# A delta-rule recurrence in chunks of 32 tokens, one head per quarter of TensorE's array, in place of chunks of 64

## What was changed

A chunk becomes 32 tokens, so a tile has eight. Tokens of head h lie in partitions 32h to 32h+31, and each product of the recurrence is made for the four heads on four parts of the array. The levels go from 6 to 5, and the inverse from five doublings (the last a special one, `top_x` and `top_off`) to four. The gram matrices are kept in the other orientation and turned by one transpose on VectorE (`rows_turned`); `ar` is no longer padded with zeros per head; `v`, `g_B`, the keys and the outputs are made in the new layout by more, smaller products. The two scalings of `bk` become one instruction on GpSimd, the four packing copies per level one on ScalarE. The `keep_clock` calls after step 1 go, and all engines' orders are rewritten for eight chunks. Mixes and low-rank projections keep their zero-padded operands.

```diff
-STEPS = 64
+STEPS = 32
...
             def v_(g):
...
-                for k in range(2):
-                    last = mm(FA[:, g * C:(g + 1) * C], xd[:, xd_slot(V_), k, g * L:(g + 1) * L], w["vW"][:, k, :],
-                              start=(k == 0), stop=(k == 1))
+                for j in range(J):
+                    tokens = slice(g * L + j * STEPS, g * L + (j + 1) * STEPS)
+                    for k in range(2):
+                        for h in range(H):
+                            last = mm(FA[quarter(h), (g * J + j) * N:(g * J + j + 1) * N], xd[:, xd_slot(V_), k, tokens],
+                                      w["vW"][:, k, h * N:(h + 1) * N], start=(k == 0), stop=(k == 1))
...
             def gram(l, own):
...
-                for b in range(J):
-                    for g in range(G):
-                        for c in range(2):
-                            j, x = 1 - b, g * 2 + c
-                            s = slice(j * STEPS, (j + 1) * STEPS)
-                            if own:
-                                rhs = right(ar[t][:, :, :, g, c, s].rearrange("p q a t -> p (q a) t"), m)
-                            else:
-                                rhs = right(ar[t][:, :, 0, g, c, s], m)
-                            for k in range(2):
-                                rows = slice(64 * k, 64 * k + 64)
...
-                                last = mm(dst, bk[:, g, c, j, k, :], rhs, start=True, stop=True)
+                for chunk in range(CHUNKS):
+                    g, j, t = place(chunk)
+                    for q in range(2 if own else 1):
+                        for h in range(H):
+                            dst = GB[quarter(h), q * 256:(q + 1) * 256].rearrange("p (k x n) -> p k x n", k=2, n=HALF)[:, :, chunk, :]
+                            last = mm(packed(dst, m), a[half(h), q, g, h // 2, t], left(bk[half(h), :, g, h // 2, t], m),
+                                      start=True, stop=True)
                 last.then_inc(S("g_mm"), 1)
...
-                for k in range(J):
-                    for c in range(2):
-                        last = tr(bank[:, (2 * k + c) * L:(2 * k + c + 1) * L],
-                                  bk[:, g, c, k, :, :].rearrange("p h s -> p (h s)"), ident[:])
...
+                for j in range(J):
+                    for k in range(2):
+                        for h in range(H):
+                            last = mm(KEY_BANKS[g][quarter(h), (2 * j + k) * N:(2 * j + k + 1) * N],
+                                      bk[half(h), k, g, h // 2, j * STEPS:(j + 1) * STEPS], ident[half(h), half(h)],
                                       start=True, stop=True)
...
             def chain_sa(chunk):
                 wait(pe, "p_done", chunk + 1)
                 for h in range(H):
-                    last = mm(CH[o:o + 64, h * N:(h + 1) * N], tinvT[steps["chain"] % 2][o:o + 64, g, h // 2, h % 2, :],
-                              pp[o:o + 64, g, h * N:(h + 1) * N], start=True, stop=True)
+                    last = mm(CH[quarter(h), N:2 * N], tinvt[steps["chain"] % 2][quarter(h), chunk, :], pp[quarter(h), :],
+                              start=True, stop=True)
...
             def chain_inc(chunk):
...
-                    last = mm(CH[r:r + 64, INC + c * N:INC + (c + 1) * N], bkt[:, g, j, c, r:r + 64], z[:, g, 1 - j, h * N:(h + 1) * N],
-                              start=True, stop=True)
+                for k, z in ((1, zv[steps["chain"] % 3]), (0, zs)):
+                    for h in range(H):
+                        last = mm(ps[half(h), 2 + h // 2, INC:INC + N], bkt[steps["chain"] % 2][quarter(h), g, j, k, :],
+                                  z[quarter(h), g, j, :], start=(k == 1), stop=(k == 0), skip_group_check=True)
                 last.then_inc(S("inc_mm"), 1)
```

More of the change, by code:

```diff
@@ L486, in own_g_B @@
                 wait(pe, "hg_done", 1)
-                for g in range(G):
-                    last = mm(DOWN[:, g * C:(g + 1) * C], h_g[:, g * L:(g + 1) * L], w["g_B"][:], start=True, stop=True)
+                for x in range(G * J):
+                    for h in range(H):
+                        last = mm(DOWN[quarter(h), x * N:(x + 1) * N], h_g[:, x * STEPS:(x + 1) * STEPS],
+                                  w["g_B"][:, h * N:(h + 1) * N], start=True, stop=True)
                 last.then_inc(S("gate_mm"), 1)
@@ L494, in diag @@
                 wait(pe, "g_stored", LEVELS)
-                for b in range(J):
[L496 to L502, removed]
+                for chunk in range(CHUNKS):
+                    g, j, t = place(chunk)
+                    for h in range(H):
+                        dst = GB[quarter(h), :].rearrange("p (k x t) -> p k x t", k=2, t=STEPS)[:, :, chunk, :]
+                        last = mm(dst, rr[half(h), g, h // 2, t], bk[half(h), :, g, h // 2, t], start=True, stop=True)
                 last.then_inc(S("diag_mm"), 1)
@@ L507, in bonus_ @@
                 wait(pe, "r_done", 1)
-                for o in range(0, 128, 32):
-                    last = mm(ZB[o:o + 32, 0:128].rearrange("p (x t) -> p x t", t=32), headsel[:],
-                              dg2[:, :, :, o:o + 32].rearrange("p g c t -> p (g c) t"), start=True, stop=True)
+                for chunk in range(CHUNKS):
+                    g, j, t = place(chunk)
+                    for h in range(H):
+                        last = mm(ZB[quarter(h), chunk:chunk + 1], dg2[half(h), g, h // 2, t], ones[half(h), 0:1], start=True, stop=True)
                 last.then_inc(S("bonus_mm"), 1)
             def gram(l, own):
-                m, t, step = 1 << l, steps["rec"] % 2, steps["rec"] + 2
+                m, a, step = 1 << l, ar[steps["rec"] % 3], steps["rec"] + 2
                 if l == 0:
@@ new lines, in inv_x @@
+                if l == 1:
+                    wait(pe, "inv1_done", 1)
+                    wait(pe, "bkt_done", 0)
+                else:
+                    wait(pe, "inv_added", l - 1)
+                wait(pe, "gl_done", l + 1)
+                for x in range(0, G * J, 2):
+                    for h in range(H):
+                        last = mm(CB[quarter(h), x * HALF:(x + 2) * HALF], gl[l % 2][quarter(h), x:x + 2, :],
+                                  right(u[quarter(h), x:x + 2, :], m), start=True, stop=True)
@@ new lines, in inv_off, with keys_to_tokens @@
+                last.then_inc(S("off_mm"), 1)
+            def keys_to_tokens(g):
+                wait(pe, "bk_scaled", LEVELS)
+                if g == 0:
+                    wait(pe, "g_stored", LEVELS)
+                else:
+                    wait(pe, "inv_added", DOUBLINGS)
+                for j in range(J):
+                    for k in range(2):
+                        for h in range(H):
+                            last = mm(KEY_BANKS[g][quarter(h), (2 * j + k) * N:(2 * j + k + 1) * N],
+                                      bk[half(h), k, g, h // 2, j * STEPS:(j + 1) * STEPS], ident[half(h), half(h)],
+                                      start=True, stop=True)
@@ L605, in keys_to_tokens, with from_state @@
                 last.then_inc(S("bkt_mm"), 1)
-            def from_state(a, chunk, bank, rows, col, start):
-                g, j, o = place(chunk)
+            def from_state(a, chunk, bank, col):
+                g, j, t = place(chunk)
                 for h in range(H):
-                    last = mm(bank[rows:rows + 64, col + h * N:col + (h + 1) * N],
-                              ar[steps["chain"] % 2][:, h % 2, a, g, h // 2, j * STEPS:(j + 1) * STEPS],
-                              state[:, h // 2, :], start=(start and h == 0), stop=False, skip_group_check=True)
+                    last = mm(bank[quarter(h), col:col + N], ar[steps["chain"] % 3][half(h), a, g, h // 2, t],
+                              state[half(h), h // 2, :], start=True, stop=False, skip_group_check=True)
@@ L632, in chain_sa, with y_before @@
                 last.then_inc(S("sa_mm"), 1)
-            def chain_y(chunk):
-                g, j, o = place(chunk)
-                rows = STEPS * j
+            def y_before(chunk):
+                g, j, t = place(chunk)
                 if steps["chain_own"]:
                     pe.wait_ge(S("y_done"), G * (steps["chain_own"] - 1) + g + 1)
-                else:
+                elif chunk == 0:
                     wait(pe, "gate_done", 0)
                     wait(pe, "bonus_done", 0)
-                from_state(1, chunk, Y_BANKS[g], rows, 0, True)
+                from_state(1, chunk, Y_BANKS[g], j * N)
+                for h in range(H):
+                    mm(Y_BANKS[g][quarter(h), j * N:(j + 1) * N], gt[steps["chain"] % 2][quarter(h), 2, chunk, :],
+                       zv[steps["chain"] % 3][quarter(h), g, j, :], start=False, stop=False, skip_group_check=True)
@@ L644, in chain_y, with y_after @@
+            def y_after(chunk):
+                g, j, t = place(chunk)
                 wait(pe, "sa_done", chunk + 1)
                 for h in range(H):
```

(220 more changed lines are left out.)

796 lines of the change are left out of this document (329 added, 467 removed).

## The computation

```python
# r, w, k, v, a, g inputs: xd = x + dx * (lambdas + tanh((x + dx * x_miu) @ x_A) @ x_B)
v, r = v_in @ vW.T, r_in @ rW.T
g = tanh(g_in @ g_A) @ g_B
w = -softplus(-(w_miu + tanh(w_in @ w_A) @ w_B)) - 0.5
k = k_in @ kW.T + tanh(k_in @ k_A) @ k_B
k = k / norm(k)                       # over all 256 channels
a_gate = 2 * sigmoid(a_time + a_in @ a_A @ a_B)
kk = k * exp(min(w / 2, 0))
# wkv7(r, w, kk, v, -k, k * a_gate), per head, S is 64 x 64:
def step(S, inp):
    sa = einsum('bhij,bhj->bhi', S, at)
    S = S * dt[:, :, None, :] + sa[..., None] * bt[:, :, None, :] + vt[..., None] * kt[:, :, None, :]
    return S, einsum('bhij,bhj->bhi', S, rt)
# group norm of y per head, + bonus (r*k*x_time summed per head, times v), * g, @ oW.T
# experts: relu(xn @ wi + bi + (xn @ lora_A[e]) @ lora_B[e]) @ wo + bo, two experts of eight per token
```

## Where the time went without the edit

| what | value |
|---|---|
| time, median of 3 | 447.77 us |
| the profiled execution: time, span of its slowest core | 447.71 us, 445.9 us |
| PE (TensorE matmul) busy, instructions | 401.8 us (90%), 6384 |
| PEld (weight load) busy | 325.7 us (73%) |
| DVE (VectorE) busy | 299.4 us (67%) |
| ACT (ScalarE) busy | 216.1 us (48%) |
| POOL (GpSimd) busy | 175.1 us (39%) |
| chain that ended last, by engine | PE 63%, DVE 18%, ACT 12%, issue 6% |
| products of the chain over chunks, busy on PE: L611, L622, L630, L646, L655 | 27.1, 21.6, 21.9, 5.3, 14.8 us |
| value projection, busy on PE: L464, x64 | 17.1 us |

### Profiler output for the unedited kernel

The page is one execution under the profiler, slowest core; times in us unless marked ns, Lnnn a source line. Parts: engine busy times, 40 slices in busy tenths (PEclk is TensorE's granted clock), DMA queues, the critical chain, the costliest instruction groups (busy, mean ns, idle before and its releaser), DMA issues.

```text
span 445.9 us, 14850 instructions; the slowest of 8 cores (442.1 to 445.9 us)
## 1 busy us (share of the span) xinstructions
PE 401.8 (90%) x6384; PEld 325.7 (73%) x6384; DVE 299.4 (67%) x604; ACT 216.1 (48%) x517; POOL 175.1 (39%) x223
## 2 busy tenths in 40 slices
PE   7898697989879999999999979997899997999996
PEld 5776466877667778777878767786677886878884
DVE  4568977696757665957694778474983577444476
ACT  1175427835483378346644664465233454325433
POOL 9203441364134423541474256500574215344031
PEclk9999799999899999999999999998999999999999
DMA  5990000000000000000000000000000000000001
GB/s 132 251 295 3 0 27 1 1 4 3 1 1 3 4 1 1 3 3 3 0 4 4 3 1 3 1 2 4 0 3 1 3 1 1 2 3 3 1 14 36
DMA packets 6417, 9.28 MB, mean 21 GB/s; under 512 B 1680, under 2 KB 4432, under 8 KB 6096
## 3 DMA queue, kind: packets, MB, share of 16 engines
q1 hardware_dynamic: 6352, 8.33, 6.7%
HBM read 7.80 MB, written 0.52 MB: 19 GB/s over the span
## 4 chain that ended last, share of the span: by engine, by line
PE 63%; DVE 18%; ACT 12%; issue 6%; POOL 0%; DVEq 0%; POOLq 0%; ACTq 0%
PE ps L546 9%; PE ps L412 6%; PE ps L611 4%; PE ps L433 3%; PE ps L351 3%; PE ps L630 3%; ACT L927 3%; PE ps L306 3%; DVE gm L1588 3%; DVE gm L1592 3%; PE ps L622 3%; PE ps L568 2%; DVE ar L1604 2%; DVE mtmp L1451 2%; PE ps L557 2%
## 5 line engine op out<-in xcount | busy, mean ns | idle before, releaser
L1296 POOL TENSOR_TENSOR bk<-bk,tot 128x256 f32<-128x256 f32 x96 | 93.8, 997 | 146.7 <-PE ps L546 146.7
L928 ACT ACTIVATE gl<-gm 32x128 f32<-32x128 f32 x160 | 49.4, 309 | 84.7 <-DVE gm L1592 55.8
L1604 DVE TENSOR_TENSOR ar<-ar,tot 128x512 f32<-128x512 f32 (+1 forms) x48 | 44.5, 928 | 61.4 <-PE ps L546 60.8
L546 PE MATMUL ps<-ar,bk 128*64 128x64 f32 (+1 forms) x1536 | 67.3, 241 | 9.8 <-DVE gm L1588 4.8
L546 PEld LDWEIGHTS ps<-ar,bk 128*64 128x64 f32 x1536 | 60.2, 140 | 17.0 <-issue 9.4
L1324 POOL TENSOR_TENSOR bk<-kh,rootd 128x512 f32<-128x512 f32 x8 | 10.1, 1268 | 81.6 <-DVE kh L1541 81.6
L412 PE MATMUL ps<-mixt,w_x_B 128*128 128x256 f32 x144 | 36.8, 398 | 5.7 <-ACT mixt L928 5.7
L1451 DVE SCALAR_TENSOR_TENSOR mtmp<-ps,prm,dx 128x256 f32<-128x256 f32 x72 | 30.7, 477 | 13.8 <-PE ps L412 13.2
L412 PEld LDWEIGHTS ps<-mixt,w_x_B 128*128 128x128 f32 x144 | 27.1, 197 | 10.4 <-issue 6.0
L927 ACT ACT_TABLE_LOAD x22 | 28.2, 1283 | 12.8 <-PE ps L457 6.8
L1592 DVE COPY_PREDICATED gm<-c_mask_g,ps 128x512 f32<-128x512 int32 x36 | 32.6, 905 | 0.0
(11 more groups left out here) (183 smaller groups left out, 824.3 us busy)
## 6 DMA issues: line engine op xcount, KB each, us to landing
x_in<-x SPq DMA_DIRECT2D x6, 256.0 KB, 5.9
w_wi<-w_wi_dram SPq DMA_DIRECT2D x1, 1024.0 KB, 8.6
w_wo<-w_wo_dram SPq DMA_DIRECT2D x1, 1024.0 KB, 11.9
x_own<-x SPq DMA_DIRECT2D x2, 256.0 KB, 7.1
w_lora_B<-w_lora_B_dram SPq DMA_DIRECT2D x1, 512.0 KB, 9.7
out<-xmt SPq DMA_DIRECT2D x4, 128.0 KB, 1.8
w_kW<-w_kW_dram SPq DMA_DIRECT2D x1, 256.0 KB, 4.1
w_vW<-w_vW_dram SPq DMA_DIRECT2D x1, 256.0 KB, 5.7
```

The lines of the kernel that those rows point to most:

```text
L546: last = mm(dst, bk[:, g, c, j, k, :], rhs, start=True, stop=True)
L928: return nc.scalar.activation(dst, src, f, **scaling)
L1296: tt(v, v, d, ALU.mult).then_inc(S(f"bk{k}_scaled"), 1)
L1604: run(v.tensor_tensor(a, a, tv.unsqueeze(1).unsqueeze(3).to_broadcast([128, 2 * queries, 4 * n, m]), ALU.mult), "ar_scaled")
```

## Timing with the edit

Slower: a run takes 6.3% more time than it did.

The changed kernel takes 475.33 us (median of 4 runs, 472.15 to 478.21) against 447.16 us before: a ratio of 1.0635, 95% interval 1.0537 to 1.0734. It is slower, where 405 us was forecast. The medians of this document take all runs, while the ratios and intervals leave out two runs in which the chip was in its slower state, one of this kernel and one of the one with wide values. The profiled execution has a span of 470.3 us on its slowest core.

The account below looks back on a forecast made before the run. TensorE was taken to bound the kernel: 21 + 11 + 14 + 25 - 11 - 5 = 55 us saved, not all reaching the end, against 12 us of new waits, gave 405 us, range 382 to 429.

Parts of the forecast that it names:

- TensorE bounds the kernel: In a 40 us middle stretch TensorE is busy 38.38 us, so its stream of products sets a step's length.
- The gram product: Gram product on TensorE: 67.4 us before, 46 us in 3200 instructions after, 21 us saved.
- The last doubling: Last doubling of the inverse: dropped, 5.5 + 5.5 us, 11 us saved.
- The keys: Keys on TensorE: from 10.0 us for 64 instructions to about 21 us for 1024 narrow ones, 11 us lost.
- the values: Value projection on TensorE: loses about 5 us.
- The chain over chunks: Chain over chunks on TensorE: from 90.7 to about 65 us at 20 to 25 ns per instruction, 25 us saved.
- New waits: Chain hand-overs to ScalarE and VectorE double, from 4 to 8 chunks a tile: 12 us of new waits taken.
- Dropping the unread products: Unread products after step 1 go: 14.2 us of TensorE saved, though part of them stood in waits.
- The way to the other side: Chain: 64 chunks each expose about 1 us, narrow 64-row products don't overlap; 455 us; chance of slower 0.07.

Follow-up runs that it names:

- the one with wide values: The changed kernel with 28 unread wide products put back and the value projection made by four wide products of a tile instead of 64 narrow ones: 466.75 us.

## Looking back

### Why the prediction was wrong

The main cause of the slowdown is that long runs of narrow products use up TensorE's instructions faster than new ones are brought, so that it stops: 24 us more of stops that end 2.2 to 2.85 us after a 16 KB block of instructions starts to load. The change did take 31 us of work from TensorE, 13 of them in products that nobody reads, but its idle time grew from 38.0 to 69.4 us, and time at half clock costs up to 23 us more. The run that shows the cause kept 54 unread filling products in the changed kernel at their places and only cut them into narrow ones of about the same total duration (30.6 against 33.3 us busy): 11 more blocks, the stops at blocks from 17.3 to 38.4 us, and the time from 470.5 to 502.6 us. The part of the clock rose by 6.3 us there. At that rate the 24 us of stops bring about 7 of the 23 us of the clock, an estimate; where the rest comes from is not shown.

Why blocks matter: TensorE now has 23072 instructions, a weight load and a product each time, where it had 12768; the difference, 10304, is 40 blocks of 256, and the loads went from 51 to 91. The closest two loads in the changed kernel start 3.3 us apart, and the next ten gaps are 3.4 to 3.6 us. A stream of narrow pairs at 16 ns a pair uses 128 pairs in 2.1 us, the gram stream at 11 ns in 1.4 us, so a long run of them overtakes the loads. In the kernel before, loads start 7.5 us apart in the median, and the stops at blocks are 0.7 us.

The Trainium skill, "Runtime: NRT & Kernel Launch", section "Instruction fetch mechanics", says that an engine's instructions are refilled in blocks of 16 KiB, 256 instructions, and that crossing a block boundary is mostly hidden. The 40 more loads for 10304 more instructions agree with the size; "mostly hidden" holds in the kernel before, 0.7 us, and not in the changed one, 25 us.

Point by point:

- That TensorE bounds the kernel was right for the middle steps. At full clock, each of the two steady steps takes 42.0 us before and 41.0 us after on the mean of the cores, and TensorE is idle 1.5 and 2.9 us of it. The loss is in the last part, from about 310 us on: 24.8 us longer, with 14.2 us more of stops at blocks and 14.4 us more lost to the clock.
- The gram product was to fall by 21 us and fell by 27 (67.4 to 40.3 us); one instruction in its stream costs 11 ns at full clock, not the 14 assumed. The last doubling went, 11 us. The keys were to lose 11 us and lost 10, the values 5 and lost 4.
- The chain over chunks was to fall from 90.7 to 65 us, and this is the term of the sum that failed: at full clock, with overlaps counted once, it holds TensorE 78.6 us before and 81.3 us after. It was priced per instruction, 20 to 25 ns, with no term for where a group ends. A group of 8 instructions (four products) takes 0.244 us, and with its products issued twice 0.356 us, so an instruction costs 14 ns, less than forecast, and the group 0.13 us on top. Of these, 0.11 us is paid when the next product takes another form of the array (32*32, 64*32): with the same form next, the group takes 0.136 us. Changes of form behind groups of the chain go from 114 to 273, about 17 us more, an estimate from these two numbers. In a steady step the chain's pieces hold TensorE 8.7 us before and 9.1 us after: half the tokens per group, twice the groups, no gain. The Trainium skill, "TensorEngine Tiling (Array Packing)", section "Key Properties", says that changing the tiling mode drains TensorE; the 0.11 us at each change agree. The 90.7 us themselves were read too high by 12, as they add busy times of short groups that overlap.
- Work fell by 31 us in all, at full clock, not by 55; the chain, 3 us more in place of 25 less, is more than the whole difference, and the gram product gave a part of it back. A fall of 43 us was forecast; from the first product to the last the mean core took 23 us longer. Of these 66 us, 24 are work, 19 idle time and 23 the clock, for which the prediction had no term.
- New waits were put at 12 us. Idle time grew by 31: 24 at instruction blocks, which the prediction had no term for, and 7 elsewhere. The largest wait for another engine is the one for the second tile's expert masks: 7.6 us after for both tiles, 2.0 before.
- Dropping the unread products was counted as 14 us gained. In the kernel before, leaving out these alone made it slower, 450.3 against 447.2 us: they had stood mostly in idle time and kept the clock up. Put back into the changed kernel they brought nothing, 476.4 us against 475.3; with 26 more it took 470.5 us, clock 0.94 to 0.96. So the clock is part of the loss, and the missing fill explains little of it: with the 28 put back, the part of the clock falls only from 30.1 to 27.0 us.
- The way to the other side that was named, about 1 us exposed at each of 64 chunks, is not what happened: waits for the chain's ScalarE copies and state additions stay at a few us in all on the slowest core (4.2 for the first copy, 2.7 for the state). And narrow products with 64 rows do overlap, since the gram stream runs at 11 ns an instruction.

What stays open: the changed kernel with 28 unread products gained 9.6 us for 3.6 us of work when its values were made by wide products, though stops at blocks fell only by 2.9; with keys made wide on top it gained nothing for 9.3 us (both put values or keys in the wrong places, so they tell of times alone), as waits for VectorE's mixes and state additions took the place. Beyond the stops, then, the order of the pieces limits too, and no run here changed that order alone.

### What to carry to other kernels

Before cutting products to fit quarters of the array, count TensorE's instructions in blocks of 256 and the time between them: here runs of narrow pairs used a block in 1.4 to 2.1 us while loads came no closer than 3.3 us, and 11 blocks added by narrow filling came with 21 us more of stops. Price short groups by the changes of form between them (0.11 us each here), and not only by the rate of a long stream; to put groups of the same form side by side follows from it, and no run here tried that. Products nobody reads should be costed by the idle time and the clock that they cover, not by their busy time.

### What the runs showed of the hardware that was not expected

TensorE can stop in the middle of a group without any wait in the program, with "issue" as releaser: 17.6 to 21.7 us per core, in every core, at up to 2.8 us each. Unread work of about the same duration at the same places, in 3000 more instructions, cost 32 us.

A change of form costs about 0.1 us, for wide products too. In the kernel before, 4 wide instructions of 256 columns take 0.866 us to the next product when the groups on both sides have the same form, 0.96 to 0.97 us with another form on one side and 1.06 us with another form on both; 8 take 1.77 and 1.92 us with the same and with another form on both sides.

Adding 26 us of unread work to the changed kernel didn't make it slower: 470.5 against 475.3 us, ratios to the kernel before of 1.0518 and 1.0635 with intervals that overlap.
